# PV with v as the weights in column tiles, a ones matrix for the row sums, and 1/sum by ln, exp and a Newton step

### What is the reference?

```python
h = layernorm(tok_table[ids] + seg_table[seg] + pos_table) * gamma + beta
x = layernorm(h)
q, k, v = (heads(x @ A @ W) for A, W in ((qA, qB), (kA, kB), (vA, vB)))
q, k = rope(q), rope(k)
att = softmax(where(causal, q @ k.T / sqrt(32), -inf))   # per head, 128 x 128
h = h + heads_back(att @ v) @ o_w                        # the change is in softmax's division and att @ v
h = h + gelu(layernorm(h) @ W0.T + b0) @ W1.T + b1
```

### What was edited?

PV turns round: for head h the weights are v of that head (128 x 32), and the transposed exponentials are streamed (128 columns). The output goes to partitions 32j to 32j + 31 with j = h mod 3, and so comes out transposed, as oT needs it. Six more matmuls with a 128 x 32 matrix of ones as weights put each sum on the same partitions, in another half of the bank. The transposes of o are gone. ScalarE takes ln of the sums and exp of minus that; VectorE multiplies the sums by that estimate, makes the Newton step, and multiplies PV by it while it moves it to SBUF. ScalarE's two operations stand between the copies of qkT and pT, and the copy of oT is gone; VectorE's three stand ahead of the low part of x2, and the reciprocal and the scaling behind the row maxima are gone. A table set with ln and exp is loaded at ScalarE's start.

```diff
@@ scalar
+            act.preload_act_table_set("natural_log_exp_and_others")
...
-                    act.mul(vaug[:, bass.ts(b, HEADS * VW)].rearrange("p (h e) -> p h e", e=VW)[:, :, 0:HD],
-                            qkv[:, 2 * D:3 * D].rearrange("p (h e) -> p h e", e=HD), rstd[1][:, b:b + 1])\
-                       .then_inc(v_done, 1)
+                    act.mul(row(v_sb, b), qkv[:, 2 * D:3 * D], rstd[1][:, b:b + 1]).then_inc(v_done, 1)
...
                     act.copy(qkT[:, :], ps_qk[0:KH, 0:4 * T]).then_inc(qkT_done, 1)
+                if is_row(t, LAG_PV):
+
+                    b = t - LAG_PV
+                    act.wait_ge(pv_ps, b + 1)
+                    if later(t, LAG_PV):
+                        act.wait_ge(inv_done, b)
+                    act.activation(ln_sum[:, :], ps_pv[0:KH, 2 * T:4 * T], ACT.Ln).then_inc(ln_done, 1)
+                    act.wait_ge(ln_done, b + 1)
+                    if later(t, LAG_PV):
+                        act.wait_ge(inv_new_done, b)
+                    act.activation(inv_sum[:, :], ln_sum[:, :], ACT.Exp, scale=-1.0).then_inc(inv_done, 1)
...
                     act.copy(pT[:, :].rearrange("p (j n) -> p j n", j=HPB), s_all).then_inc(pT_done, 1)
-                if is_row(t, LAG_PV):
-
-                    b = t - LAG_PV
-                    act.wait_ge(oT_ps, b + 1)
-                    if later(t, LAG_PV):
-                        act.wait_ge(ow_ps, b)
-                    act.copy(oT[:, :], ps_pv[0:KH, 0:2 * T]).then_inc(oT_done, 1)
@@ vector, between the statistics of layer 0 and the low part of x2
+                if is_row(t, LAG_OW):
+
+                    b = t - LAG_OW
+                    dve.wait_ge(inv_done, b + 1)
+                    dve.tensor_tensor(inv_t[:, :], ps_pv[0:KH, 2 * T:4 * T], inv_sum[:, :], ALU.mult)\
+                       .then_inc(inv_t_done, 1)
+                    dve.wait_ge(inv_t_done, b + 1)
+                    dve.scalar_tensor_tensor(inv_new[:, :], inv_t[:, :], 2.0, inv_sum[:, :], ALU.subtract, ALU.mult,
+                                             reverse0=True).then_inc(inv_new_done, 1)
+                    dve.wait_ge(inv_new_done, b + 1)
+                    if later(t, LAG_OW):
+                        dve.wait_ge(ow_ps, b)
+                    dve.tensor_tensor(oT[:, :], ps_pv[0:KH, 0:2 * T], inv_new[:, :], ALU.mult).then_inc(oT_done, 1)
@@ vector, behind the row maxima
-                if is_row(t, LAG_PV):
-
-                    b = t - LAG_PV
-                    pv3 = ps_pv[:, 0:HEADS * VW].rearrange("p (h e) -> p h e", e=VW)
-                    dve.wait_ge(pv_ps, b + 1)
-                    dve.reciprocal(rsum[:, :].unsqueeze(2), pv3[:, :, HD:VW]).then_inc(rsum_done, 1)
-                    dve.wait_ge(rsum_done, b + 1)
-                    if later(t, LAG_PV):
-                        dve.wait_ge(oT_ps, b)
-                    dve.tensor_tensor(o[:, :].rearrange("p (h e) -> p h e", e=HD), pv3[:, :, 0:HD],
-                                      rsum[:, :].unsqueeze(2).to_broadcast([T, HEADS, HD]), ALU.mult)\
-                       .then_inc(o_done, 1)
@@ tensor
-                    for h in range(HEADS):
-                        s = 2 * (h % HPB) + h // HPB
-                        mm = pe.matmul(ps_pv[:, h * VW:(h + 1) * VW], pT[:, s * T:(s + 1) * T],
-                                       vaug[:, bass.ds(b * (HEADS * VW) + h * VW, VW)], start=True, stop=True,
-                                       skip_group_check=True)
+                    for denominators in (True, False):
+                        for h in range(HEADS):
+                            j, c = h % HPB, h // HPB
+                            s, col = 2 * j + c, (2 * denominators + c) * T
+                            weights = ones_hd[:, :] if denominators else v_sb[:, b * D + h * HD:b * D + (h + 1) * HD]
+                            mm = pe.matmul(ps_pv[j * HD:(j + 1) * HD, col:col + T], weights,
+                                           pT[:, s * T:(s + 1) * T], start=True, stop=True, skip_group_check=True)
...
-                if is_row(t, LAG_PV):
-
-                    b = t - LAG_PV
-                    pe.wait_ge(o_done, b + 1)
-                    for c in range(2):
-                        mm = pe.transpose(ps_pv[0:KH, c * T:(c + 1) * T], o[:, c * KH:(c + 1) * KH], ident[:, :])
-                    mm.then_inc(oT_ps, 1)
```

More of the change, by code:

```diff
@@ L27 @@
 PB = 512
-VW = HD + 1
 GROUP = 4
@@ L126, in lm_layer @@
         qkT = sb("qkT", [KH, 4 * T])
-        vaug = sb("vaug", [T, B * HEADS * VW])
+        v_sb = sb("v_sb", [T, B * D])
         nmax = sb("nmax", [T, HEADS])
@@ L130, in lm_layer @@
         pT = sb("pT", [T, HEADS * T])
-        rsum = sb("rsum", [T, HEADS])
-        o = sb("o", [T, D])
+        ones_hd = sb("ones_hd", [T, HD])
+        ln_sum = sb("ln_sum", [KH, 2 * T])
+        inv_sum = sb("inv_sum", [KH, 2 * T])
+        inv_t = sb("inv_t", [KH, 2 * T])
+        inv_new = sb("inv_new", [KH, 2 * T])
         oT = sb("oT", [KH, 2 * T])
@@ L191, in lm_layer @@
         rope_parts = sem("rope_parts")
-        rsum_done = sem("rsum_done")
+        ln_done = sem("ln_done")
+        inv_done = sem("inv_done")
+        inv_t_done = sem("inv_t_done")
+        inv_new_done = sem("inv_new_done")
         norm0_done = sem("norm0_done")
@@ L208, in lm_layer @@
         pv_ps = sem("pv_ps")
-        o_done = sem("o_done")
-        oT_ps = sem("oT_ps")
         oT_done = sem("oT_done")
@@ L338, in _ @@
             pool.memset(causal[:, :], 0.0).then_inc(pool_c, 1)
-            pool.memset(vaug[:, :].rearrange("p (n e) -> p n e", e=VW)[:, :, HD:VW], 1.0).then_inc(pool_c, 1)
+            pool.memset(ones_hd[:, :], 1.0).then_inc(pool_c, 1)
             pool.memset(half_neg[:, :], -0.5).then_inc(pool_c, 1)
```

### What does the profiler show before the change?

One profiled execution on the slowest core, in us unless ns is written; L12 is line 12 of the kernel. 1 busy time (PEld: TensorE's weight loads), 2 busy tenths in 40 slices (PEclk: granted clock), 3 DMA queues, 4 the chain that ended last, 5 costly groups with the idle time before them and its releaser, 6 DMA issues. The chain is left out here.

```text
span 225.9 us, 4205 instructions
## 1 busy us (share of the span) xinstructions
PE 196.7 (87%) x1364; PEld 172.2 (76%) x1364; DVE 155.2 (69%) x399; ACT 110.9 (49%) x287; POOL 109.0 (48%) x204
## 2 busy tenths in 40 slices
PE   0597799789996999999999999898559999999874
PEld 0584686668986988998889879787337898998774
DVE  0597559679868677887779765643499658586562
ACT  2355345386655668666785568643724323332200
POOL 4846888989899776668663421110392000000000
PEclk9999999999997999999999999999976999999999
DMA  6690010101100000000000000000000002002021
GB/s 161 133 335 19 17 39 1 35 5 32 38 0 3 1 0 4 0 3 0 3 1 1 3 1 0 3 0 0 0 0 3 0 1 70 3 0 70 0 87 52
DMA packets 4997, 6.35 MB, mean 28 GB/s; under 512 B 761, under 2 KB 4153, under 8 KB 4978
## 3 DMA queue, kind: packets, MB, share of 16 engines
q1 hardware_dynamic: 3794, 3.90, 5.5%
q0 software_dynamic: 768, 1.57, 2.5%
q10 hardware_dynamic: 416, 0.64, 1.2%
HBM read 4.54 MB, written 1.57 MB: 27 GB/s over the span
## 5 line engine op out<-in xcount | busy, mean ns | idle before, releaser
L354 POOL TENSOR_TENSOR ve<-mv,eps_sb 128x1 f32<-128x1 f32 x48 | 11.4, 237 | 47.3 <-DVE mv L573 47.3
L446 ACT ACTIVATE p<-ps_s,nmax 128x128 f32<-128x128 f32 x96 | 26.6, 376 | 7.5 <-DVE nmax L649 7.5
L356 POOL TENSOR_TENSOR rstd<-ve,half_neg 128x1 f32<-128x1 f32 x48 | 28.4, 592 | 3.8
L922 PE MATMUL ps_s<-w_parts,hT_hi 128*128 128x384 f32 x72 | 21.9, 357 | 2.3 <-DVE hT_lo L704 1.3
L856 PEld LDWEIGHTS ps_pv<-vaug,pT 128*128 128x128 f32 x192 | 23.5, 192 | 0.1
L475 ACT ACTIVATE vaug<-ps_qkv,rstd 128x192 f32<-128x192 f32 x16 | 6.8, 422 | 33.9 <-issue 30.2
L794 PE MATMUL ps_qkv<-wqkv_hi,x1T 128*128 128x288 f32 x96 | 21.1, 332 | 2.5 <-ACT qkT L501 2.3
L856 PE MATMUL ps_pv<-vaug,pT 128*128 128x33 f32 x192 | 22.9, 270 | 0.0
L702 DVE CAST hT_hi<-h_act 128x512 fp32r<-128x512 f32 x24 | 11.8, 491 | 12.8 <-PE ps_pv L924 12.8
L866 PE MATMUL ps_qkv<-ident,cos_part 128*96 128x128 f32 x64 | 16.4, 293 | 4.5 <-DVE sin_part L641 4.5
L794 PEld LDWEIGHTS ps_qkv<-wqkv_hi,x1T 128*128 128x128 f32 x96 | 15.9, 210 | 5.4 <-issue 4.0
(11 more groups left out here) (129 smaller groups left out, 510.3 us busy)
## 6 DMA issues: line engine op xcount, KB each, us to landing
w<-in_w_fc SPq DMA_DIRECT2D x1, 1152.0 KB, 5.6
out<-H SPq DMA_DIRECT2D x3, 384.0 KB, 2.6
w<-in_w_proj SPq DMA_DIRECT2D x1, 576.0 KB, 7.0
rows_sb<-in_rows_in SPq DMA_DIRECT2D x1, 480.0 KB, 6.5
out<-H SPq DMA_DIRECT2D x4, 96.0 KB, 1.6
proj_sb<-in_qkv_low_rank ACTq DMA_DIRECT2D x1, 324.0 KB, 6.0
H<-in_tok_table,ids_seg_sb POOLq DMA_INDIRECT x16, 2.7
pos_rope_sb<-in_pos_rope ACTq DMA_DIRECT2D x1, 160.0 KB, 2.4
```

The costliest lines, as they stand in the source:

```text
L356: pool.tensor_tensor(rstd[k][:, b:b + 1], ve[k][:, :], half_neg[:, :], ALU.pow)\
L446: e = act.activation(p[:, h * T:(h + 1) * T], s_bank[h // 2][:, (h % 2) * T:(h % 2 + 1) * T], ACT.Exp, bias=nmax[:, h:h + 1])
L922: pe.matmul(ps_y[r][:, 0:2 * D], hT["hi"][:, w], w1_parts[:, 2 * m * D:(2 * m + 2) * D], start=(m == 0), stop=(m == HC - 1), skip_group_ch ...
```

### How fast was the old version?

| | |
|---|---|
| median of three runs | 226.93 us (226.58 to 228.81) |
| profiled execution | 227.7 us, its span 225.9 us |
| granted TensorE clock, mean | 0.977 |
| TensorE matmul / VectorE / ScalarE / GpSimd busy | 87% / 69% / 49% / 48% of the span |
| one steady step (exponentials begin at 99.81 and at 106.87 us) | 7.06 us |
| 90 to 105 us, busy of 15 us: TensorE / VectorE / ScalarE | 14.77 / 12.12 / 9.87 |
| idle of VectorE ahead of the low part of x2 (60 to 150 us, 12 rows, released by ScalarE's high part) | 12.1 us |
| idle of TensorE ahead of the QKV matmul in one step, released by the qkT copy | 0.23 us |
| the two transposes of o in a step | 0.38 us |

### What did the forecast say?

The prediction took a gapless loop of ScalarE and VectorE to close the 7.06 us step; 13 steps at 0.55 us (7.2 us) plus under 1 us for the earliest gave 226.9 + 7.6 = 234.5 us, between 229.5 and 240.

### What happened to the run time?

New time over old: 1.0141, so slower.

The changed kernel takes 230.70 us (median of 10 runs, 229.99 to 234.54) against 227.09 us in the same comparison (10 runs, 226.58 to 230.00): 1.0141 times the time before, with a 95% interval of 1.0102 to 1.0179. It is slower by about 3.2 us; the medians differ by 3.6, because the ratio leaves out the slow runs (234.15 and 234.54 us of the changed kernel, 230.00 of the one before). The profiled execution took 232.05 us with a span of 230.2 us, 1.35 us above its median; that of the kernel before, 227.7 us, was 0.6 above its own. The mean granted clock of the former was 0.970, where executions of the same kernel at 0.984 or 0.985 had spans of 228.2 to 229.3 us. In the steady stretch, from 80 to 126 us, the granted clock was 1.00 in both traces.

What follows compares the result with a forecast made beforehand.

Steps and rivals of the forecast that it cites:

- the step on the sum: Whole kernel: 13 steps at 0.55 us are 7.2 us, earliest steps add under 1 us; 226.9 + 7.6 gives 234.5 us.
- Step 1: Steady steps: a gapless loop of ScalarE and VectorE closes the 7.06 us step, though TensorE looks like the limit.
- TensorE as the true limit: Steady steps, other side: VectorE's new operations fit its idle 1 us, TensorE's saved 0.6 us shortens 13 steps: 219 us.
- Step 2: ScalarE ahead of the rope: oT copy goes, two dependent operations of 0.37 us each come, about 0.5 us more.
- Step 3: VectorE: three operations at 0.45 us each, then the low parts; rope starts about 105.25 instead of 104.72, 0.5 to 0.6 us more.
- Step 4: Whole kernel: 13 steps at 0.55 us more are 7.2 us; TensorE's gain becomes idle time, waiting for rope and exponentials.
- the early steps: Earliest steps, full of VectorE work: they add under 1 us to the 7.2 us.
- the count of 13: Number of steps charged the full 0.55 us more each, giving 7.2 us.

### Why the prediction had the direction right and the size wrong

**The main cause.** The kernel became 3.2 us slower because ScalarE's ln and exp stand in a loop of ScalarE and VectorE that closes the steady step: exponentials, ScalarE's copies and its high parts (x1 and x2 rounded to fp32r), VectorE's low parts (what the rounding leaves over), the rope products and the row maxima, which release the next exponentials. From the start of the qkT copy to that of the x2T copy ScalarE takes 1.94 us with ln and exp (0.48 to the start of ln, 0.45 to exp, 0.33 to the pT copy, 0.68 for that copy), and 1.53 us with the oT copy that they replace (0.57, 0.69 and 0.27): 0.41 us more, in every step, for 16 rows. Where neither TensorE nor GpSimd held up the loop, the step was 6.97 us with TensorE's new PV and the plain copy, and 7.42 us with ln and exp. With only ln and exp taken out of the changed kernel, and VectorE's three operations kept, the kernel took 224.57 us instead of 230.70. What TensorE saves gives about 2 us of it back (the step on the sum, below).

**Step 1, the loop of ScalarE and VectorE closes the step, not TensorE: right in the main.** With TensorE's change alone (a plain copy of PV on ScalarE, no division) the kernel took 225.93 us, 0.991 times the time before, where TensorE as the true limit would have given 219 us. With the ones matmuls issued twice, TensorE had 0.43 us more work in a step, and the steady steps stayed at 7.54 us.

**Step 2, 0.5 us more on ScalarE: right in kind, measured 0.41 to 0.45 us.** ln and exp took 0.42 us each instead of the forecast 0.37, did not overlap (0.45 from start to start), and the qkT copy ahead of them cost the next operation 0.48 instead of 0.57 us.

**Step 3, VectorE's three operations set the start of the rope: wrong in the mechanism, right in the number by luck.** They took 0.42 us each, near the forecast 0.45, and ended 2.71 us behind the start of the qkT copy, where 2.77 were forecast. But ScalarE's high parts, pushed back by ln and exp, ended just when VectorE was ready for the low part of x1. With the two Newton operations removed, and GpSimd's embedding cut short in both kernels to keep it from disturbing, the step was 7.42 us with and without them. They fill time in which VectorE would wait 0.89 us for ScalarE. The rope did begin 3.56 us behind the start of the qkT copy, where the forecast had 3.57 and the kernel before 3.04; but with the embedding cut short it began 3.38 us behind, with or without the Newton operations. So of the 0.52 us more, 0.34 came from ScalarE's high parts ending later and 0.18 from the low part of x1 being slowed beside GpSimd; none came from VectorE's three operations, to which the forecast had put them.

**Step 4, 0.55 us in each of 13 steps, with TensorE's saving counted as idle time: this is the step that failed.** The term came to 7.2 us, and with the early steps to 7.6 us in all; the measured change is 3.2 us by the ratio, and 4.45 us over the 15 distances of the two traces. The base was a step of 7.06 us, and that step did grow by the forecast amount, to 7.58. But TensorE's saving, put at nothing in the sum, was worth about 2 us: with TensorE's change alone the kernel took 0.991 times the time before (0.987 to 0.995, that is 1.1 to 3.0 us less). For before the change every second step took 7.31 us, because TensorE's transposes of p came late and ScalarE waited for them ahead of the pT copy:

```profile
95.18 0.80 ACT L508 COPY pT<-ps_s 128x768 f32<-128x768 f32 x1 [0.20 <-PE ps_s L911]
```

In the step of 7.06 us that copy waited for nothing:

```profile
102.25 0.80 ACT L508 COPY pT<-ps_s 128x768 f32<-128x768 f32 x1
```

The 7.31 us steps also became 7.58, a growth of 0.27. So the mean step grew by 0.36 us (7.19 to 7.55), not 0.55: TensorE's saving was not all idle time, it took away a wait that came every second step. Two of the last steps, forecast at the full rate by the count of 13, grew by 0.05 and 0.08 us only (6.95 to 7.00, 5.78 to 5.86); there TensorE held the step before: ScalarE waited 0.24 and 0.54 us for its transposes ahead of the pT copy, and TensorE's change alone shortened the steps to 6.60 and 5.61 us. Over the 15 distances the growth is 1.49 us in the first five, 2.19 in the six steady ones and 0.77 in the last four.

**What the 0.36 us are made of.** TensorE's change alone brings the mean step from 7.19 to 7.10 us. ln and exp add 0.45 us (6.97 to 7.42, both free of disturbance). VectorE's three operations add nothing, as they end within a wait for ScalarE. The overlap of VectorE's low parts with GpSimd's embedding costs 0.13 us a step both with TensorE's change alone (7.10 less 6.97) and in the changed kernel (7.55 less 7.42), so it is no part of the difference of these two. The prediction left this overlap out; in the step it started from, the low part of x2 already took 0.49 us beside GpSimd, and in the changed kernel the low part of x1 takes 0.58.

**What stays open.** The two traces differ by 4.3 us in span and 4.45 us over the 15 distances, the medians by 3.6 us and the ratio gives 3.2. The profiled executions were 1.35 and 0.6 us above the medians of their kernels, which accounts for the 0.75 us between 4.35 (232.05 less 227.7) and 3.6; which steps that excess lies in is not known. That the low parts take longer because of GpSimd's operations was shown by cutting these short. It fits that in the kernel without ln and exp, where GpSimd's first embedding operation began 0.38 us behind the low part of x1, the low parts took 0.36 and 0.42 us and GpSimd's operation 0.50; a kernel with only the embedding moved was not run, and what the two engines share there is not shown by these runs.

### What carries over to other kernels?

Read several steps of a pipeline before one of them is taken as the base of a sum: steps that alternate between 7.06 and 7.31 us have two limits, and a change that adds to one of them costs the longer step only what goes beyond the other. Do not put work saved on another engine at nothing before you have looked for waits on it in every step. Where an addition delays two engines of one loop, the delays are not added: follow each to the point where they meet, and look which ends last; operations that fall into a wait that lasts anyway are free. When work on VectorE moves by a few tenths of a microsecond, look at what GpSimd does at the new place, because that can cost more than the work itself.

### What did the runs show of the hardware?

- VectorE's operations with both inputs in SBUF can become slower beside GpSimd's: the low part of x2 took 0.36 us alone and 0.69 us when it began 0.03 us behind a GpSimd operation of 192 columns, the low part of x1 0.42 and 0.75 us. With GpSimd's operations cut to 1 column both were back at 0.36 or 0.37 and 0.42 us. The rope products, whose inputs are one tile in PSUM and one table in SBUF, stayed at 0.60 and 0.40 us beside the same GpSimd operations. The Trainium skill says in "SBUF — State Buffer", "Who interferes with whom", that a VectorE instruction with two SBUF inputs contends with a GpSimd instruction that reads SBUF, and that one with at most one SBUF input, outside the two-port modes, does not; the traces agree with both.
- Which of the two engines pays changes with a few hundredths of a microsecond. With TensorE's change alone, the low part of x1 took 0.42 us and GpSimd's operation 0.72 when the latter began 0.06 us behind the low part; they took 0.74 and 0.51 us when it began 0.03 us behind.
- So less work on VectorE made the steady steps longer: 7.91 us in the mean without the Newton step, 7.55 with it, since the low parts then began together with the embedding. The kernel took 233.09 us against 230.70, with intervals that overlap.
- Twelve fp32 matmuls with 32 columns of weights and 128 streamed columns, on three column tiles, took 1.07 us.
